# Local attention: the window mask added by VectorE on the way out of PSUM instead of by TensorE in PSUM

## The edit

The four mask matmuls go; the first of each pair of score matmuls now starts its PSUM region and the second adds to it. VectorE adds the mask (bf16, broadcast over heads and sequences) while it writes the scores to `e` in SBUF. The maximum and the subtraction then work on `e`, the subtraction in place. The release of the score banks still waits for the subtraction.

```diff
             def scores():
-                for j in range(4):
-                    pe.matmul(two(s_ps[:, j, 0:256]), ident_bf, window.unsqueeze(1).to_broadcast([128, 2, 128]), start=True, stop=True)
+                pe.sem_inc(sem["scores_begun"], 1)
                 for b in range(2):
...
                                     mm = pe.matmul(s_ps[32 * i:32 * i + 32, j, at:at + 64], qr[rows, z, b * SEQ + 32 * w:b * SEQ + 32 * w + 32],
-                                                   kr[rows, z, b, 32 * w:32 * w + 64], start=False, stop=True, skip_group_check=True)
+                                                   kr[rows, z, b, 32 * w:32 * w + 64], start=(z == 0), stop=(z == 1), skip_group_check=True)
...
             def softmax_input(u):
                 banks = s_all.rearrange("p j (b r) -> p j b r", r=64)
                 ve.wait_ge(sem["s_done"], START + u + 1)
-                ve.tensor_reduce(mx[:, :, :], banks, X_AXIS, ALU.max).then_inc(sem["max_ready"], 1)
+                bias = window.unsqueeze(1).unsqueeze(1).to_broadcast([128, 4, 2, 128])
+                ve.tensor_tensor(e[:, :, :].rearrange("p b (t j r) -> p j b t r", t=2, j=4), s_all.rearrange("p j (b t r) -> p j b t r", b=2, t=2),
+                                 bias.rearrange("p j b (t r) -> p j b t r", t=2), ALU.add).then_inc(sem["masked"], 1)
+                ve.wait_ge(sem["masked"], START + u + 1)
+                rows = e[:, :, :].rearrange("p b (k r) -> p (b k) r", r=64)
+                ve.tensor_reduce(mx[:, :, :].rearrange("p a k -> p (a k)"), rows, X_AXIS, ALU.max).then_inc(sem["max_ready"], 1)
                 ve.wait_ge(sem["max_ready"], START + u + 1)
-                ve.tensor_tensor(e[:, :, :].rearrange("p b (t j r) -> p j (b t) r", t=2, j=4), banks,
-                                 mx[:, :, :].unsqueeze(3).to_broadcast([128, 4, 4, 64]), ALU.subtract).then_inc(sem["sub_ready"], 1)
+                ve.tensor_tensor(rows, rows, mx[:, :, :].rearrange("p a k -> p (a k)").unsqueeze(2).to_broadcast([128, 16, 64]),
+                                 ALU.subtract).then_inc(sem["sub_ready"], 1)
```

More of the change, by code:

```diff
@@ L1219, in local_stage @@
             "sqq_ready", "sqk_ready", "qm_ready", "km_ready", "qa_ready", "ka_ready", "ssq_done", "ln_ready", "rn_ready",
-            "bc_done", "q_ready", "k_ready", "v_done", "v_ready", "vw_free", "vw_loaded", "values_begun", "copy_begun", "s_done", "max_ready",
+            "bc_done", "q_ready", "k_ready", "v_done", "v_ready", "vw_free", "vw_loaded", "values_begun", "scores_begun", "masked", "copy_begun", "s_done", "max_ready",
             "sub_ready", "e_ready", "t_done", "et_ready", "pv_done", "rden_ready", "on_ready", "turn_done", "ot_ready", "wo_done",
```

## What the kernel has to compute

```python
mask = (it < jb) | (it > jb + w) | (jb == -1)
sim = jnp.einsum('bhwie,bhwje->bhwij', bq, bk2) * QK_SCALE
sim = jnp.where(mask, -jnp.finfo(sim.dtype).max, sim)
attn = jax.nn.softmax(sim, -1)
out = jnp.einsum('bhwij,bhwje->bhwie', attn, bv2)
```

## Where the time went without the edit

| What | Number |
|---|---|
| profiled execution / its span | 7928.43 / 7926.6 us |
| TensorE busy, whole span | 6645.9 us (84%) |
| VectorE busy, whole span | 4195.6 us (53%) |
| GpSimd busy, whole span | 1481.7 us (19%) |
| the attention's mask matmuls, L1326 | x768 (192 units), median 273 ns |
| first score matmul of the round shown below | 3301.01 us |
| mask matmuls of the next round begin | 3317.08 us |
| VectorE maximum, L1653 / subtraction, L1655 | 1225 / 1225 ns, x192 |
| VectorE idle before L1642 (scaling of q) in the round | 1.34 us |
| next projections, L1301, begin in the round | 3307.83 us |
| ScalarE idle before L1514 (keep_values), until a value DMA lands | 0.88 us |
| TensorE waits for projection weights, L1301 | 59.0 us in 18 waits |
| granted TensorE clock, 2112 to 6150 us / whole span | 0.95 / 0.886 |

### One profiled run, no edit

One profiled execution on the slowest core, in us unless ns is written; L12 is line 12 of the kernel. 1 busy time (PEld: TensorE's weight loads), 2 busy tenths in 40 slices (PEclk: granted clock), 3 DMA queues, 4 the chain that ended last, 5 costly groups with the idle time before them and its releaser, 6 DMA issues. The chain is left out here.

```text
span 7926.6 us, 245448 instructions
## 1 busy us (share of the span) xinstructions
PE 6645.9 (84%) x104074; PEld 3957.7 (50%) x104074; DVE 4195.6 (53%) x6555; ACT 3136.5 (40%) x5611; POOL 1481.7 (19%) x1195
## 2 busy tenths in 40 slices
PE   7997997777699889979988997998899677598676
PEld 3444664444466456636645663665566222255222
DVE  3443112544466556637645663665566377244677
ACT  4554333222344434444443444444344355222333
POOL 1322000111233123313312330331233000000111
PEclk9998998666799989989998998999899878799777
DMA  0000000000022112202211220221122000000000
GB/s 24 0 0 21 0 0 4 0 0 0 25 60 63 33 47 64 63 23 58 65 33 47 64 61 24 59 61 38 47 61 63 10 0 0 21 0 0 8 0 11
DMA packets 415674, 229.41 MB, mean 29 GB/s; under 512 B 35097, under 2 KB 408481, under 8 KB 414761
## 3 DMA queue, kind: packets, MB, share of 16 engines
q1 hardware_dynamic: 415536, 227.35, 11.4%
HBM read 33.43 MB, written 2.10 MB: 4 GB/s over the span
## 5 line engine op out<-in xcount | busy, mean ns | idle before, releaser
L1635 DVE TENSOR_TENSOR ffn_mn<-ffn_s_ps,ffn_tab 128x1024 f32<-128x1024 f32 x768 | 888.0, 1218 | 279.5 <-ACT ffn_sq L1496 279.5
L1602 POOL TENSOR_TENSOR ffn_qr<-ffn_mn 128x512 f32<-128x512 f32 x384 | 479.8, 1271 | 2302.5 <-PE ffn_s_ps L1335 2266.3
L1301 PE MATMUL ffn_s_ps<-ffn_xs,ffn_wp 128*128 (+1 forms) x1536 | 767.8, 646 | 122.9 <-ACT ffn_xs L1483 63.9
L1335 PE MATMUL ffn_s_ps<-ffn_kr,ffn_qr 32*32 32x64 f32 x49152 | 604.8, 230 | 64.4 <-issue 64.3
L1502 ACT ACTIVATE ffn_ot<-ffn_st_ps 128x512 f32<-128x512 f32 x384 | 210.9, 595 | 1099.8 <-PE ffn_st_ps L1358 1099.8
L389 ACT ACTIVATE attn_e<-attn_st_ps 128x512 f32<-128x512 f32 x768 | 416.8, 594 | 518.1 <-PE attn_st_ps L309 515.4
L1335 PEld LDWEIGHTS ffn_s_ps<-ffn_kr,ffn_qr 32*32 32x32 f32 x49152 | 542.8, 105 | 136.2 <-issue 114.9
L1653 DVE TENSOR_REDUCE ffn_mx<-ffn_s_ps 128x16 f32<-128x1024 f32 x192 | 235.2, 1225 | 589.4 <-PE ffn_s_ps L1335 589.4
L1301 PEld LDWEIGHTS ffn_s_ps<-ffn_xs,ffn_wp 128*128 128x128 f32 x1536 | 297.4, 204 | 499.9 <-issue 464.6
L1496 ACT ACTIVATE ffn_sq<-ffn_s_ps 128x1024 f32<-128x1024 f32 x384 | 393.0, 1026 | 323.2 <-PE ffn_s_ps L1301 323.0
L992 PE MATMUL ffn_h_ps<-ffn_xs,ffn_w 128*128 128x512 f32 x1024 | 484.7, 621 | 33.2 <-ACT ffn_xs L1033 24.8
(11 more groups left out here) (263 smaller groups left out, 11589.1 us busy)
## 6 DMA issues: line engine op xcount, KB each, us to landing
ffn_vw<-ffn_vs SPq DMA_DIRECT2D x1152, 130.0 KB
ffn_vw<-ffn_vs SPq DMA_DIRECT2D x384, 65.0 KB
ffn_vw<-ffn_vs SPq DMA_DIRECT2D x384, 32.5 KB
ffn_wp<-f_wp SPq DMA_DIRECT2D x25, 384.0 KB, 3.1
ffn_w<-f_w SPq DMA_DIRECT2D x3, 2048.0 KB
ffn_wm<-f_wm SPq DMA_DIRECT2D x6, 580.5 KB, 3.7
ffn_wo<-f_wo SPq DMA_DIRECT2D x24, 128.0 KB, 2.0
x_res<-x_t SPq DMA_DIRECT2D x1, 2048.0 KB
```

Of the source, the lines that this page charges most:

```text
L1301: mm = pe.matmul(s_ps[:, 2 * a + z, :], w_qk[:, a, z, :], xs[:, at_group(g)], start=True, stop=True)
L1335: mm = pe.matmul(s_ps[32 * i:32 * i + 32, j, at:at + 64], qr[rows, z, b * SEQ + 32 * w:b * SEQ + 32 * w + 32], kr[rows, z, b, 32 * w:32 * ...
L1602: add = pool.tensor_tensor(dst, two(mn[:, a, 0, z, :]), two(mn[:, a, 1, 1 - z, :]), ALU.add)
L1635: op = ve.tensor_tensor(both(mn[:, a, k, :, :]), both(s_ps[:, 2 * a:2 * a + 2, :]), tab[:, a, k, :, :].unsqueeze(2).to_broadcast([128, 2, ...
```

## Timing with the edit

The kernel needs nearly the same time, 0.25% more.

The kernel takes 7946.59 us (median of 12 runs, 7935.4 to 7953.92) against 7924.96 us before (12 runs): ratio 1.0025, 95% interval 1.0016 to 1.0034, so slower; the medians differ by 21.6 us. The profiled execution has a span of 7952.1 us. VectorE is busy for 4407.1 us (before 4195.6), TensorE for 6565.2 (before 6645.9), and GpSimd, on which no instruction was changed, for 1670.9 (before 1481.7).

What follows compares the result with a forecast made beforehand. TensorE hardly rests in a 16.61 us local attention unit, and where it rests it waits for VectorE. +0.21 us over some 174 units (+37) and -10 us in 18 gave about +27 us: 7950 us, range 7860 to 8075.

Steps and rivals of the forecast that it cites:

- That GpSimd would be held up, and by what: In local attention, the subtraction with both inputs in SBUF goes between GpSimd's four adds; the last ends 1.23 us later.
- That the length alone would fit: At the end of the scores, the added VectorE operation of about 1.23 us fits into 1.34 us of VectorE idling.
- The sum: Per unit 0.75 - 0.54 = +0.21 us, some 174 units +37 us, 18 units -10 us: about +27 us, 7950 us.
- The loss: The rotary multiplies begin 0.7 to 0.75 us later per unit, behind a scaling of k delayed by GpSimd's adds.
- The gain: Taking the four mask matmuls off TensorE's path before the scores saves 0.54 us per unit, alone 104 us.
- The 18 rounds that wait for weights: These units still gain 0.54 us each from the removed mask matmuls, -10 us in all.
- The way to the other side: VectorE and GpSimd miss each other; about 0.3 us saved per unit, down to the value transfers; 7865 us; faster 0.26.

## Looking back

### Why the prediction was right, and which of its terms were not

**The main cause.** The change took 0.43 us per unit off TensorE's path, and the VectorE side of it gave 0.40 back on the way to the rotary multiplies. Shown from both sides: with the mask matmuls put back and VectorE copying instead of adding, a round takes 17.00 us, with the change 16.57, before 16.60. And with the row maxima in PSUM and the score banks released after the mask add, the same change takes 16.17 us per round and 7878 us in all, 0.6% less than before. So two limits made the 0.40 us, one right behind the other: the subtraction with both inputs in SBUF holds up GpSimd's adds for k, and it ends one operation later, which keeps the score banks from the next projection. Lifting the first alone gave 16.43, the second alone 16.57. With the rounds level, the loss that is left comes mainly from the ends of the six layers, where the pipeline empties: 38.24 us on average instead of 34.65.

**That GpSimd would be held up, and by what: right.** The prediction said that the subtraction, now with both inputs in SBUF, would take turns with GpSimd's adds. The adds for k went from a mean of 1275 ns to 1767, the first of a pair up to 2316, and VectorE waited 209.9 us for them. Moving the 16 maxima of each partition to PSUM, with the operations, their lengths and their moment unchanged, brought the adds back to a mean of 1278 ns and the kernel to 7908 us. The Trainium skill, "SBUF — State Buffer", section "Who interferes with whom", says that a VectorE instruction with two SBUF inputs contends with a GpSimd instruction that reads SBUF, and that the order of issue decides which of the two is blocked; here the subtraction started 0.06 us ahead and GpSimd was the one that lost, so the trace agrees. It lost 1.01 us, a little less than the 1.16 us that the subtraction still had to run.

**That the length alone would fit: nearly.** The prediction put the end of the three VectorE operations just ahead of the scaling of q and saw no cost in that. There it left out that the next projection waits for the same subtraction: it came 0.34 us after TensorE was ready. Behind the held adds this cost nothing (releasing the banks right after the mask add, with the adds still held, left the round at 16.57 us). Once the adds were free it was worth 0.26 us per round, 16.43 against 16.17.

**The sum: right total, wrong terms.** This is the step that failed. The prediction took 0.54 us per unit as saved and 0.75 as lost, +0.21 in each of 174 units, less 0.54 in the 18 that wait for weights, and came to +27 us. Measured, 0.43 was saved and 0.41 lost, and the units from first to last of a layer took 1.8 us less than before (552.66 against 554.44).

- The loss was smaller since the adds were held for 1.01 us and not for a whole subtraction of 1.23, and since the multiplies start some 0.1 us before the recorded end of the scaling of k.
- The gain was smaller since VectorE starts on the scores 3308.98 - 3305.77 = 3.21 us after the first score matmul, where it took 3304.12 - 3301.01 = 3.11 with the mask matmuls in front. The run with the mask back on TensorE shows 3.11 again. Why the scores take 0.1 us longer without it was not tried.
- The 18 rounds that wait for weights became 0.1 us shorter on average (21.73 to 21.63) and not 0.54: TensorE waited longer for the weights instead, 68.2 us in 18 waits where it had been 59.0.
- The ends of the layers were in no term. There no next unit covers the new operation or the held adds. They were longer by 6 x 3.6 = about 21.5 us. So that the predicted 7950 us lies so near the measured 7946.59 is in part luck, since two errors cancelled: +27 us in the rounds, where 11 us were gained, and nothing at the ends.

**The way to the other side** was that the two engines miss each other, which was taken to be worth 0.3 us per unit, down to the wait for the value transfers, and to end at 7865 us. With both limits lifted the kernel came to 7878 us and the round to 16.17 us: ScalarE's copy of the values (keep_values), whose wait of 0.88 us the prediction took as the next limit, waited for them only 1.8 us in the whole kernel (154.8 before), so the transfers set no floor there.

**Open.** What made the ends 3.6 us longer was not taken apart by runs of its own, but the six ends of a profile come at different granted clocks, and like can be set beside like. Two of them, before and then after (start and end, length, busy us of the engines, and near the end of the line the mean granted clock):

```profile
4043.34:4079.68 36.34, 26.82 (x584) 17.45 (x582) 12.62 (x17) 9.00 (x13) 4.95 (x4) 0.77 0.22 55
```

```profile
4055.77:4093.49 37.72, 24.35 (x579) 16.09 (x577) 14.98 (x19) 8.89 (x13) 5.98 (x4) 0.82 0.22 56
```

Before, an end took 36.34 us at 0.77, 35.4 at 0.81 (two) and 33.2 to 34.2 at 0.85 to 0.90; after, five took 38.0 to 39.0 at 0.78 and one 37.72 at 0.82. An estimate from these: at like clock an end is about 2 us longer, through the held adds and the longer chain (3.77 against 2.52 us from the scores to the exponential), and the other 1.5 us go with the lower clock. With the adds free the ends averaged 36.6 us, and 37.4 with the banks released early as well. Why the granted clock was lower there stays open. In the two profiled executions, whose spans differ by 25.5 us, 15.8 lie in the stage. The stage also began 7.6 us later in the profiled execution after, behind stages that the change does not touch; that is not put down to it.

### What to carry to other kernels

When work moves from TensorE to VectorE, look not only at whether VectorE has the time but at where its operands now lie: a second input in SBUF can hold up GpSimd (here by 1.01 us in each unit), and what waits for GpSimd is then late. A small operand that is read again, such as a row maximum, can be kept in a free corner of PSUM. A gain and a loss per round are to be followed to the same event (here the start of the multiplies), since limits that lie side by side show their worth only when all are taken away; and the rounds that empty the pipeline want a sum of their own.

### What was not expected of the hardware

- A held GpSimd add shows no idle time: its wait is inside its recorded length (2316 ns for 1278), so the page reports it as busier, 1670.9 us for 1481.7, with the same work.
- A broadcast operand read from PSUM costs the subtraction nothing: its mean is 1221 ns with the maxima in PSUM and 1225 with them in SBUF; the maximum takes 1228 ns into PSUM and 1220 into SBUF.
- At a layer's end, after a rest of 3.78 us, the same late projection took 3.19 us where it took 1.88 before the change; the mean granted clock of that stretch fell from 0.85 to 0.78 of 2.4 GHz. In the kernel with the maxima in PSUM the rest was 2.76 us and the projection took 3.58, so the length of that one rest does not decide it.
